# Stage 3 of a six-stage decoder: the order of copies and products in a step, and how PSUM banks are shared

## The edit

On ScalarE the exps of a step now come ahead of its copy of transposed probabilities; on VectorE the products (`corrs`) come ahead of the copy. The transposed probabilities get two banks, taken in turn by the step's parity, so that transposes wait for the copies two steps back and not for the last one. The second bank comes from the items, which now share one bank: each item waits until the one right before it has been read.

```diff
--- before.py
+++ after.py
@@ -1975,7 +1975,7 @@
                 corr, v_next = take_rest_of_odd(CORRS, 2 * P), take_rest_of_odd(QT, D)
                 sums_rows = nc.dram_tensor("l1a_sums_rows", [H, T], F32).ap()
                 inverse_rows = nc.dram_tensor("l1a_inverse_rows", [H, T], F32).ap()
-                S, LB, TB, Z, J = [banks[0][:], banks[1][:]], [banks[2][:], banks[3][:]], banks[4][:], banks[5][:], [banks[6][:], banks[7][:]]
+                S, LB, TB, Z, J = [banks[0][:], banks[1][:]], [banks[2][:], banks[3][:]], [banks[4][:], banks[7][:]], banks[5][:], banks[6][:]
                 bv_wide = probsT[:, 0, :, 0:P]
                 pads_made, zeroed, bv_spread, bias_made = sem("pads_made"), sem("zeroed"), sem("bv_spread"), sem("bias_made")
                 item_ready, g_made, v_copied, v_moved = sem("item_ready"), sem("g_made"), sem("v_copied"), sem("v_moved")
@@ -2034,14 +2034,14 @@
                 for b in range(NB + 1):
                     order += [(b, n) for s in range(STEPS) for n in AT.get(s, []) if exists(b, n)]
                 NUMBER = {key: n for n, key in enumerate(order)}
-                BEFORE = {key: order[n - 2] for n, key in enumerate(order) if n >= 2}
+                BEFORE = {key: order[n - 1] for n, key in enumerate(order) if n >= 1}
                 LOOP_ITEMS = NUMBER[3, "t0"] - NUMBER[2, "t0"]
 
                 def number_of(b, name):
                     return NUMBER[b, name] if isinstance(b, int) else (b - 1) * LOOP_ITEMS + NUMBER[1, name]
 
                 def bank_of(b, name):
-                    return J[NUMBER[b if isinstance(b, int) else 1, name] % 2]
+                    return J
 
                 def taken(b, name):
 
@@ -2174,17 +2174,12 @@
 
                         def transposes(b, s):
                             pe.wait_ge(exp_done, b * STEPS + s + 1)
-                            if s == 0:
-                                wait_copies(pe, b, -1)
-                            elif s == -STEPS:
-                                wait_copies(pe, b - 1, -1)
-                            else:
-                                wait_copies(pe, b, s - 1)
+                            wait_copies(pe, b, s - 2)
                             for j in range(2):
                                 slot = (2 * s + j) % PROBS
                                 for c in range(first_col(s), 2 * P, P):
                                     x = 2 * P * j + c
-                                    last = nc.tensor.transpose(TB[:, x:x + P], probs[:, slot, c:c + P], L.ident)
+                                    last = nc.tensor.transpose(TB[s % 2][:, x:x + P], probs[:, slot, c:c + P], L.ident)
                             last.then_inc(probsT_ready, 1)
 
                         def values(b, gr):
@@ -2295,7 +2290,7 @@
                         if p % 2 == 0 and qt < 3:
                             wait_positive(eng, values_done, b * G + (gr if s >= 0 else gr - G) - 1)
                         out = probsT[:, gr % 2, i:i + 2, x0:x0 + 2 * P - c0]
-                        in_ = TB.rearrange("p (j c) -> p j c", j=2)[:, :, c0:2 * P]
+                        in_ = TB[s % 2].rearrange("p (j c) -> p j c", j=2)[:, :, c0:2 * P]
                         if e == 0:
                             nc.scalar.activation(out, in_, ACT.Copy).then_inc(probsT_copied[0], 1)
                         else:
@@ -2366,10 +2361,10 @@
 
                         def iteration(b):
                             for s in range(STEPS):
+                                if present(b, s - EXP_LAG):
+                                    exps(b, s - EXP_LAG)
                                 if present(b, s - COPY_LAG) and copier((s - COPY_LAG) % STEPS) == 0:
                                     copy_probsT(act, 0, b, s - COPY_LAG)
-                                if present(b, s - EXP_LAG):
-                                    exps(b, s - EXP_LAG)
                                 if present(b, s):
                                     tanh(b, s)
                                 if s % 8 == Z_STEP % 8 and present(b, s - Z_STEP):
@@ -2492,10 +2487,10 @@
 
                         def iteration(b):
                             for s in range(STEPS):
+                                if present(b, s - 2):
+                                    corrs(b, s - 2)
                                 if present(b, s - COPY_LAG) and copier((s - COPY_LAG) % STEPS) == 1:
                                     copy_probsT(dve, 1, b, s - COPY_LAG)
-                                if present(b, s - 2):
-                                    corrs(b, s - 2)
                                 if s == 1 and present(b, -1):
                                     denominators(b, 7)
                                 if s == 3 and present(b, -1):
```

## The computation

```python
def _genetic_fitness(g):                       # g: (b, h, 512, 16)
    dot = einsum('bhid,bhjd->bhij', g, g)
    corr = dot / (|g_i| * |g_j| + 1e-08)
    corr = (corr * m + 1.0) / 2.0              # m: 0 <= i - j <= 128
    denom = mean(corr, axis=3) + 0.5
    sum_inv = sum(1.0 / denom, axis=2)
    fitness = 1.0 / (denom * sum_inv)
    return softmax(corr * fitness[..., None] where m, -1e10 elsewhere)
out = einsum('bhij,bhjd->bhid', attn, v) @ Wo.T + bo
x = layernorm(x + out)
```

## The kernel as it stood

| what | value |
|---|---|
| median of 3 runs | 5003.8 us (5003.64 to 5004.03) |
| profiled execution | 4998.0 us, span 4996.2 us |
| busy over the whole span | PE 85%, DVE 48%, ACT 35%, POOL 24% |
| exp instructions of stage 3 (L2355), 2800 to 3200 us | 196, two a step: 98 steps in 400 us |
| ScalarE waiting for transposes (L2300 on L2187), same stretch | 144.7 us |
| VectorE waiting for transposes (L2302 on L2187), same stretch | 170.9 us |

### Its profile

The page is one execution under the profiler, slowest core; times in us unless marked ns, Lnnn a source line. Parts: engine busy times, 40 slices in busy tenths (PEclk is TensorE's granted clock), DMA queues, the critical chain, the costliest instruction groups (busy, mean ns, idle before and its releaser), DMA issues. The chain is left out here.

```text
span 4996.2 us, 71932 instructions
## 1 busy us (share of the span) xinstructions
PE 4250.4 (85%) x20364; PEld 2565.0 (51%) x20364; DVE 2387.4 (48%) x6374; ACT 1769.0 (35%) x4341; POOL 1205.5 (24%) x2195
## 2 busy tenths in 40 slices
PE   7888888889988878878778777777589999799998
PEld 4555555544444446656544444444333333388877
DVE  4444444445454555555433444444266666343333
ACT  4343333334343321111134444444245555321111
POOL 2222222223232233223234444444200000000000
PEclk9999999999999988989866666666689999799999
DMA  1000000010000000000010000000254343100000
GB/s 59 13 13 13 13 13 13 9 58 16 16 31 16 24 29 13 17 21 13 21 37 14 22 22 22 21 15 23 80 128 120 97 118 90 31 13 25 13 25 13
DMA packets 132762, 168.46 MB, mean 34 GB/s; under 512 B 20852, under 2 KB 95476, under 8 KB 131700
## 3 DMA queue, kind: packets, MB, share of 16 engines
q1 hardware_dynamic: 132600, 166.73, 11.4%
HBM read 114.71 MB, written 51.38 MB: 33 GB/s over the span
## 5 line engine op out<-in xcount | busy, mean ns | idle before, releaser
L344 POOL TENSOR_SCALAR arena<-arena 128x512 f32<-128x512 f32 (+3 forms) x800 | 464.5, 583 | 1320.7 <-DVE arena L456 1256.6
L435 ACT ACTIVATE arena<-bank,arena 128x512 f32<-128x512 f32 (+3 forms) x768 | 439.6, 579 | 284.7 <-DVE arena L452 280.7
L452 DVE TENSOR_REDUCE arena<-bank 128x1 f32<-128x512 f32 (+3 forms) x768 | 416.0, 548 | 227.5 <-PE bank L379 138.3
L388 PE MATMUL bank<-consts,arena 128*128 128x128 f32 x2304 | 389.8, 288 | 134.6 <-DVE arena L425 100.5
L1309 DVE TENSOR_REDUCE arena<-bank 128x1 f32<-128x512 f32 x512 | 339.8, 688 | 205.0 <-PE bank L1082 199.4
L2172 PE MATMUL bank<-arena 16*128 16x256 f32 (+1 forms) x1024 | 242.0, 562 | 199.4 <-DVE weights_odd L2449 197.6
L388 PEld LDWEIGHTS bank<-consts,arena 128*128 128x128 f32 x2304 | 248.7, 142 | 304.4 <-POOL arena L344 164.6
L227 POOL TENSOR_TENSOR small<-small,consts 128x4 f32<-128x4 f32 x48 | 48.8, 1016 | 1446.1 <-DVE small L207 1433.6
L1236 ACT ACTIVATE arena<-bank 128x512 f32<-128x512 f32 x512 | 295.7, 597 | 285.5 <-PE bank L1093 271.6
L375 PE MATMUL bank<-arena 64*128 64x512 f32 (+3 forms) x1536 | 361.1, 537 | 9.5 <-ACT arena L435 7.6
L1498 PE MATMUL bank<-experts_parts 128*128 128x512 f32 x1440 | 350.8, 394 | 14.9 <-DVE experts_parts L1620 14.3
(11 more groups left out here) (259 smaller groups left out, 7619.6 us busy)
## 6 DMA issues: line engine op xcount, KB each, us to landing
tokens_after<-result SPq DMA_DIRECT2D x40, 512.0 KB, 3.2
tokens<-tokens_after SPq DMA_DIRECT2D x40, 512.0 KB, 4.0
residual<-tokens_after SPq DMA_DIRECT2D x40, 512.0 KB, 3.9
l1x_q_rows<-arena_parts SPq DMA_DIRECT2D x24, 512.0 KB, 3.8
l1x_k_rows<-arena_parts SPq DMA_DIRECT2D x24, 512.0 KB, 3.8
arena_parts<-l1x_q_rows SPq DMA_DIRECT2D x64, 192.0 KB, 4.6
arena_parts<-l1x_k_rows SPq DMA_DIRECT2D x64, 192.0 KB, 5.0
arena<-l1a_inverse_rows SPq DMA_DIRECT2D x128, 64.0 KB, 2.0
```

Source lines behind the costliest of these rows:

```text
L344: nc.gpsimd.tensor_scalar(pr, pr, A.rinv[:, u:u + 1], 1.0, ALU.mult, ALU.mult).then_inc(A.probs_ready, 1)
L388: last = nc.tensor.transpose(A.TB[u % 2][:, k * P:(k + 1) * P], A.probs[:, u % P_SLOTS, k * P:(k + 1) * P], A.ident)
L435: nc.scalar.activation(A.probs[:, u % P_SLOTS, 0:nk], A.S[u % PAIR_BANKS][:, 0:nk], ACT.Exp, bias=A.negmax[:, u:u + 1], accum_out=A.sums[: ...
L452: nc.vector.tensor_reduce(A.negmax[:, u:u + 1], A.S[u % PAIR_BANKS][:, 0:nk], AX, ALU.max, negate=True).then_inc(A.negmax_ready, 1)
```

## Measured

The edit saved 3.3% of the run time.

The changed kernel takes 4837.5 us (median of 4 runs, 4826.4 to 4841.6) against 5003.7 us for the kernel before in the same runs (5001.7 to 5004.0). The ratio is 0.9665, with a 95% interval from 0.9648 to 0.9682: 166 us faster. The profiled execution took 4836.3 us, with a span of 4834.6 us.

A forecast was written before the change was run, and what follows sets the result against it. Stage 3 was taken as bound by a TensorE-VectorE loop, not one engine's work. Net saved waits of about 110 us plus some 50 us from the clock gave 4840 us, range 4700 to 4965 us; faster 0.88.

The forecast's parts named there:

- The main cause: Stage 3: VectorE's copy waits for transposes ahead of the products, so TensorE stands 1.46 us; products first shortens the loop.
- saved waits: TensorE in stage 3: fewer waits for products, less new waits for the items' one bank, net about 110 us.
- the clock: TensorE in stage 3: fewer gaps lift the granted clock modestly, by a fifth, worth some 50 us more.
- The second bank: Transposed probabilities in stage 3: another bank keeps transposes from waiting for the copy; no size of its own.
- Waits for products: TensorE's dots in stage 3: about 207 us of waiting falls to 50 us, some 0.3 us left per plain step.
- The single item bank: Items in stage 3: some 5 to 8 added waits of 0.7 to 1 us an iteration, about 45 us.
- E3: One of five items in stage 3 forecast to wait, one step behind another item whose reader comes late; 0.7 to 1 us.
- The way to a slower kernel: Items stall TensorE on one bank at most of 19 items, 2 us each, 300 us; about 5080 us; slower 0.09.
- ScalarE's order: ScalarE in stage 3: busy 44.79 of 100 us, said to leave room; no gain was sized for its order.

## Afterwards

### Why the prediction was right

The prediction was 4840 us, from 4700 to 4965, and the measured time is 4837.5 us, 166 us below the kernel before. The main cause was right. That the number was met within 3 us is partly luck: 14 us too much was forecast of saved waits and some 30 us too little of the clock, and the untouched stages took 16 us longer in the trace. The second bank was given a part that it hardly has.

- **The main cause was named, and it is shown.** The kernel gains because VectorE takes the two products of a step ahead of its copy of transposed probabilities. The next dot products of TensorE (dots) may overwrite their bank only when VectorE's products have read it; in the old order the products stood behind a copy that itself waited for the transposes, so dots, transposes, copy and products ran one after the other. With nothing changed but VectorE's order the kernel took 4795.5 us against 5006.0 us before, 210 us faster, and the waits of dots for products fell from 197.6 to 56.5 us. In that trace the changed stage is 206 us shorter (790 against 996 us), 122 us of it less idle time of TensorE and 84 us shorter matmuls. The Trainium skill, "Perfetto Trace Analysis", section "Tensor Engine Instruction (MATMUL, LD_WEIGHTS)", says that VectorE and ScalarE take their instructions strictly in order. By that rule a product cannot pass a copy that waits, and the trace agrees: before, VectorE sat 1.17 us for the transposes, copied for 0.69 us and started a product only as the copy ended.
- **Waits for products.** The forecast was a fall from about 207 us to 50 us. Measured: from 197.6 to 55.7 us. The 207 us are a little high because 400 us of the middle were taken for the whole: the dots of the stage took 995 us, not 1045. The 50 us were right as a sum, but not in their make-up: they were put down to some 0.3 us in every plain step, as two products outlast the transposes a little. One step does show 0.35 us, but 67 of 256 steps waited at all, and for 0.83 us in the mean.
- **The single item bank.** The 19 small matmul groups of an iteration, the items, share one PSUM bank after the change and wait for the reader of the item before. The forecast was some 5 to 8 waits of 0.7 to 1 us an iteration, about 45 us. Measured: 52 waits over the stage, 46.0 us, 0.88 us each. Of the five items named as waiting (in the kernel's names t1, E3, g1, s0 and v0) only E3 shows no wait; s4, s5 and s7, which were not named, wait too, and g0 a little (0.8 us in all). Saved waits less these make 95.9 us against the forecast of about 110; TensorE's idle time fell by 97 us.
- **The way to a slower kernel** was a stall of 2 us at most of the 19 items, 300 us in all. No wait for the item bank was longer than 1.6 us, and 52 of them came in the stage. The time given for that case, about 5080 us, is not its own sum: 5003.8 us and 300 less 207 make 5097.
- **The clock, the term that was mis-sized.** The forecast allowed some 50 us, from the same 16 matmuls at 6.44 us and at 3.72 us; the trace grants 0.57 over the first stretch and 1.00 over the second. TensorE's busy time for the same matmuls fell from 784.0 to 703.2 us, by 81 us, as the granted clock rose from 0.64 to 0.71, a mix of the levels of 1.2 and 2.4 GHz. The rise came with less idle time (212.0 us before, 114.8 us after). The Trainium skill, "TensorE: Matmul & The Clock Gate", section "What's actually happening", puts it so: "the default state is throttled, and activity releases the throttle." By that rule less idle time should give a higher clock, and before against after agrees. Two changed kernels do not follow the total idle time alone: with the second bank for transposes left out of the change it was 103.3 us at a clock of 0.66, with that bank 114.8 us at 0.71. No run changed the gaps and nothing else, so what of the 81 us each gap is worth stays open.
- **What hid the difference.** The stages that the change does not touch took 16 us longer in the trace after, which hid that the stage gained 178 us where about 160 were forecast. Nothing shows this to be an effect of the change: from trace to trace the first dots of the stage start between 2549.3 and 2574.4 us.
- **The step that failed: what the second bank is for.** The prediction put it that "the second bank keeps transposes from waiting", as a part of what frees the loop. With both new orders and the old banks the kernel took 4773.7 us, 64 us less than the whole change, and its transposes waited 6.2 us for copies. The banks alone, in the old order, made it slower: 5031.7 against 5006.0 us. So the two new orders bring about 232 us, and the exchange of banks gives about 64 us of it back. Taken apart, with both new orders: letting the items share one bank costs about 85 us (4859.1 against 4773.7 us), and the second bank for transposes is worth about 21 us (4859.1 without it, 4837.5 with it; the intervals of the two ratios touch). Of the 85 us only some 43 are waits for the item bank; in the traces 56 us of the cost are longer matmuls, at a granted clock of 0.66 against 0.72. The prediction priced the item bank by its waits alone.
- **ScalarE's order** was taken for slack ("ScalarE and GpSimd leave room"). It is worth about 22 us (4795.5 without it, 4773.7 with it): a copy ahead of exps and tanh lets the matmuls of the norms wait 14.1 us for tanh, against 1.8 us. The intervals of the two ratios all but touch, so its size is rough.

### What to carry to other kernels

Where two engines hand work to and fro, put the instruction that the other engine waits for ahead of the one that waits for it; look in the queue for a copy that stalls in front of it. The wait that ends last in the stage shows this at once, and the move adds no work. Buy buffers only after that, for a wait that is left: once the order was right, the one bank cost 6 us of waits, while taking a bank from the items to double it brought 46 us of waits and made the kernel 64 us slower than the new orders alone.

### What the runs showed of the hardware that was not expected

Nearly half of the stage's gain (81 of 178 us) was no saved wait but shorter matmuls, through the granted clock. The clock did not follow the idle time alone: the changed kernel without its second bank for transposes had 11.5 us less idle time in the stage than the changed kernel (103.3 against 114.8), but the lower clock, 0.66 against 0.71, and was slower (4859.1 against 4837.5 us).

Stages 0 to 2 are the same code in all six traces, and yet the first dots of stage 3 start between 2549.3 and 2574.4 us. The busy time of TensorE up to there moves with it, 2165.9 us in the earliest and 2188.2 us in the latest, at a granted clock of 0.95 and 0.94. Differences of some 20 us between single traces of this kernel say nothing by themselves; the stage's own rows and the medians do.
